# A second, denser order of the edge slots (416 columns instead of 496) for the attention sum

**Trace summary.** The page is one execution under the profiler, slowest core; times in us unless marked ns, Lnnn a source line. Parts: engine busy times, 40 slices in busy tenths (PEclk is TensorE's granted clock), DMA queues, the critical chain, the costliest instruction groups (busy, mean ns, idle before and its releaser), DMA issues. The chain is left out here.

```text
span 2929.9 us, 49224 instructions
## 1 busy us (share of the span) xinstructions
PE 2310.0 (79%) x14159; PEld 1766.3 (60%) x14160; DVE 1748.2 (60%) x5315; ACT 771.8 (26%) x2031; POOL 853.8 (29%) x873
## 2 busy tenths in 40 slices
PE   6777788669998998997299973677788787148996
PEld 3211333248887887886199942566666665047993
DVE  7999999853332232223744457577777775864334
ACT  0388677331111110002233331111111110133331
POOL 0000000030001000000255511677777774214550
PEclk7699999889999999996599966698888886558996
DMA  3000122143333333323522220411111138011224
GB/s 73 1 1 1 60 94 94 50 129 109 102 107 112 93 101 114 102 79 117 169 66 72 71 101 11 144 30 29 30 29 30 29 27 21 4 41 56 69 67 144
DMA packets 194415, 203.66 MB, mean 70 GB/s; under 512 B 45850, under 2 KB 162414, under 8 KB 194264
## 3 DMA queue, kind: packets, MB, share of 16 engines
q1 hardware_dynamic: 158520, 130.75, 14.6%
q0 software_dynamic: 32864, 65.77, 10.9%
q10 hardware_dynamic: 2880, 5.24, 0.5%
HBM read 139.55 MB, written 61.63 MB: 69 GB/s over the span
## 5 line engine op out<-in xcount | busy, mean ns | idle before, releaser
L1049 PE MATMUL ps<-big 128*128 128x256 bf16 (+1 forms) x5625 | 638.4, 274 | 18.7 <-DMA big<-convs_held 18.7
L1049 PEld LDWEIGHTS ps<-big 128*128 128x128 f16 x5625 | 552.0, 98 | 94.1 <-DMA big<-convs_held 19.5
L1853 POOL DMA_INDIRECT gat_sum_msg<-gat_table,gat_sum_idx x496 | 470.2, 948 | 227.6 <-issue 149.1
L1887 PE MATMUL ps<-big,gat_sum_hot 128*128 128x260 f32 x992 | 321.6, 479 | 122.5 <-DVE big L1943 122.2
L1887 PEld LDWEIGHTS ps<-big,gat_sum_hot 128*128 128x128 f32 x992 | 217.1, 236 | 203.3 <-DVE big L1943 168.6
L1943 DVE TENSOR_TENSOR big<-big,ps 128x260 f32 x496 | 210.9, 425 | 72.6 <-issue 37.8
L802 PE MATMUL ps<-big 128*128 128x400 f16 x992 | 210.5, 337 | 35.8 <-DVE big L772 21.8
L1596 PEld LDWEIGHTS ps<-moe_experts_x_t,moe_experts_w 128*128 128x128 f32 x1920 | 227.5, 195 | 5.0 <-issue 2.0
L1596 PE MATMUL ps<-moe_experts_x_t,moe_experts_w 128*128 128x128 f32 x1920 | 228.1, 278 | 1.2 <-DVE moe_experts_x_t L1548 1.2
L1607 PE MATMUL ps<-big,moe_experts_hid_t 128*128 x960 | 217.8, 380 | 3.5 <-ACT moe_experts_hid_t L1534 3.5
L774 DVE TENSOR_SCALAR big<-iota_h,slots_number 128x800 f16<-128x800 f16 x496 | 212.3, 428 | 0.0
(11 more groups left out here) (339 smaller groups left out, 3212.6 us busy)
## 6 DMA issues: line engine op xcount, KB each, us to landing
big<-counts SPq DMA_DIRECT2D x120, 480.0 KB, 5.0
counts<-big SPq DMA_DIRECT2D x100, 200.0 KB, 1.9
big<-in_L_ffn_w SPq DMA_DIRECT2D x8, 2048.0 KB, 14.4
pieces<-big POOLq DMA_DIRECT2D x75, 192.0 KB, 2.8
big<-in_L_ffn_W SPq DMA_DIRECT2D x4, 2048.0 KB
gat_sum_msg<-gat_table,gat_sum_idx POOLq DMA_INDIRECT x496, 2.4
big<-y_table SPq DMA_DIRECT2D x28, 256.0 KB, 8.4
xn_table<-moe_gate_xn SPq DMA_DIRECT2D x50, 128.0 KB, 1.7
```

The lines of the kernel that those rows point to most:

```text
L1049: last = pe.matmul(sums[u % 2][:, 0:width], adj[:, jj % 2, w, i * P:(i + 1) * P], part[:, n % 2, q, w, 0:width], start=(w == 0 and q == 0) ...
L1853: pool.indirect_dma_start(out=msg[:, g, c, :], out_offset=None, in_=table[:, :], in_offset=bass.IndirectOffsetOnAxis(ap=idx[:, g, c:c + 1] ...
L1887: pe.matmul(sums[c], hot[:, g, c, :], val[:, g % 2, c, :], start=True, stop=True).then_inc(summed, 1)
```

**Old kernel.**

| quantity | value |
|---|---|
| median of the runs | 2930.86 us |
| the profiled execution's own time | 2931.61 us |
| its span in the profile | 2929.9 us |
| granted TensorE clock, mean | 0.855 |
| TensorE busy | 2310.0 us (79%) |
| VectorE busy | 1748.2 us (60%) |
| ScalarE busy | 771.8 us (26%) |
| GpSimd busy | 853.8 us (29%), 873 instructions |

**Task.**

```python
x = x + _L0_gnn_ref(_layernorm(x), ...)      # three graph convolutions over the edges
x = x + _L0_ffn_ref(_layernorm(x), ...)      # mixture of 16 experts
x = x + _L1_gnn_ref(_layernorm(x), ..., edge_index)
x = x + _L1_ffn_ref(_layernorm(x), ...)      # mixture of 8 experts

def _L1_gnn_ref(h, W, Wl, Wr, b, edge_index):
    x = h @ W
    el, er = x @ Wl.T, x @ Wr.T
    e = jnp.exp(jax.nn.leaky_relu(el[src] + er[dst], negative_slope=0.2))
    rowsum = jax.ops.segment_sum(e, src, num_segments=N)
    w = e / jnp.maximum(rowsum, EPS)[src]
    heads = [segment_sum(w[:, hd:hd + 1] * x[dst], src, num_segments=N) for hd in range(H)]
    return jax.nn.elu(jnp.stack(heads, axis=1) + b).reshape(N, ...)
```

**Change tried.** A new phase `regroup` between `degrees` and `convolutions` stores the slots of the first order, packed into one word each (`dst_slot` x 256 + `dst_local`), to a DRAM table, and works out for each slot of a second order, padded for the 25 windows only (416 columns), where its word lies. GpSimd gathers these words, one column of 128 in each of 416 gathers, about a third of them in each layer of `convolutions`. The stores of the pieces move from GpSimd's queue to ScalarE's. After the last layer VectorE unpacks the words. `gat_sum` runs over 416 columns.

```diff
+EG = -(-((EDGES + TILES * P) // P) // 8) * 8
 # place_edges
+            link(dve.tensor_copy(k.cols[B, 0:1], inc[:, EM - 1:EM]))
+            link(dve.tensor_copy(k.cols[B, 1:2], count))
+            link(dve.tensor_copy(k.cols[B, 2:3], base))
-            link(dve.tensor_scalar(k.win_src[:], win_ps, float(TILES - 1), None, ALU.min))
-            pe.matmul(win_ps, third, past, start=True, stop=True)
...
+def regroup(k, order, edges):
+            # gpsimd
+            pool.iota(slot[:], pattern=[[P, EG]], base=0, channel_multiplier=1, ...).then_inc(numbered, 1)
+            # sync
+            sp.wait_ge(packed, 1)
+            sp.dma_start(edges.rearrange("(p c) o -> p (c o)", p=P), both[:]).then_inc(stored, 16)
+            sp.wait_ge(stored, 16)
+            # tensor
+            for g in range(GROUPS):
+                last = pe.matmul(cols_ps[:, g, 0:3], k.ident[B, g:BUCKETS:GROUPS], k.cols[B, :], start=True, stop=True)
+            last.then_inc(spread, 1)
+            pe.wait_ge(counted, 1)
+            pe.matmul(ends_ps[:, 0:1], k.before[w, w], chunks[:], start=True, stop=True)
+            pe.matmul(ends_ps[:, 1:2], k.upto[w, w], chunks[:], start=True, stop=True).then_inc(placed, 1)
+            pe.wait_ge(hot_ready, 1)
+            pe.wait_ge(valued, 2)
+            for i, j in enumerate(drawing):
+                if i >= 5:
+                    pe.wait_ge(used, i - 4)
+                pe.matmul(bank_of(i), rows[:, j, :], hot[:], start=True, stop=True).then_inc(drawn, 1)
+            pe.matmul(win_ps, number[:], hot[:], start=True, stop=True).then_inc(windowed, 1)
+            # vector
+            dve.scalar_tensor_tensor(both[:], k.dst_slot[:], 256.0, k.dst_local[:, 0:EC], ALU.mult, ALU.add).then_inc(packed, 1)
...
+            dve.wait_ge(numbered, 1)
+            for g in range(GROUPS - 1):
+                dve.wait_ge(drawn, 2 * g + 1)
+                dve.tensor_tensor(over[:], slot[:], bank_of(2 * g), ALU.is_ge).then_inc(used, 1)
+                dve.wait_ge(used, 2 * g + 1)
+                dve.wait_ge(drawn, 2 * g + 2)
+                dve.tensor_tensor(over[:], over[:], bank_of(2 * g + 1), ALU.mult).then_inc(used, 1)
+                dve.wait_ge(used, 2 * g + 2)
+                link(dve.tensor_tensor(at[:], slot[:] if g == 0 else at[:], over[:], ALU.add))
+            dve.wait_ge(drawn, 7)
+            link(dve.tensor_tensor(order.at[:], at[:], bank_of(6), ALU.add))
+            dve.wait_ge(drawn, 8)
+            link(dve.tensor_tensor(order.valid[:], slot[:], bank_of(7), ALU.is_lt))
+            link(dve.tensor_scalar(lane[:], order.at[:], 127, None, ALU.bitwise_and))
+            link(dve.tensor_scalar(order.at[:], order.at[:], 7, None, ALU.logical_shift_right))
+            link(dve.scalar_tensor_tensor(order.at[:], lane[:], float(EC), order.at[:], ALU.mult, ALU.add))
+            dve.wait_ge(windowed, 1)
+            link(dve.tensor_copy(k.win_src[:], win_ps))
 # convolutions, gpsimd
             for n in range(LAYERS):
-                for t in range(TILES):
-                    pool.wait_ge(parts_ready, n * TILES + t + 1)
-                    pool.dma_start(kept_rows[t], part[:, n % 2, :, t, 0:D]).then_inc(kept, 16)
                 pool.wait_ge(kept, 16 * TILES * (n + 1))
...
                 pool.wait_ge(aliased, 16 * (n + 1))
+                for c in range(n * EG // LAYERS, (n + 1) * EG // LAYERS):
+                    pool.indirect_dma_start(out=slots.packed[:, c:c + 1], out_offset=None, in_=edges[:, :],
+                                            in_offset=bass.IndirectOffsetOnAxis(ap=slots.at[:, c:c + 1], axis=0)
+                                            ).then_inc(fetched_edges, 16)
 # convolutions, scalar: keep(d - 3) after first(d - 1) for layer 0, keep(TILES + u) after second(TILES + u) later
+            def keep(d):
+                n, t = d // TILES, d % TILES
+                act.wait_ge(parts_ready, d + 1)
+                act.dma_start(kept_rows[t], part[:, n % 2, :, t, 0:D]).then_inc(kept, 16)
 # convolutions, vector, at the end
             dve.wait_ge(added, TILES)
+            low = slots.at[:]
+            dve.wait_ge(fetched_edges, 16 * EG)
+            link(dve.tensor_scalar(low, slots.packed[:], 255, None, ALU.bitwise_and))
+            link(dve.tensor_tensor(k.dst_local[:, 0:EG], low, slots.valid[:], ALU.mult))
+            link(dve.tensor_scalar(k.dst_slot[:, 0:EG], slots.packed[:], 8, None, ALU.logical_shift_right))
 # gat_sum, each engine
-            run(pool, EC // G, Q, body)
+            run(pool, EG // G, Q, body)
```

More of the change, by code:

```diff
@@ L152, in allocate @@
     k.dst_local = sb("dst_local", [P, EC + 8])
-    k.win_src = sb("win_src", [1, EC], I32)
+    k.win_src = sb("win_src", [1, EG], I32)
+    k.cols = sb("cols", [P, 3])
     k.slot_low = sb("slot_low", [P, max(C0, C1)], I32)
@@ L585, in place_edges @@
         ranks = [ps[0:EP, 1 + j, 0:EM] for j in range(2)]
-        owner_ps, win_ps, group_ps = ps[0:1, 3, 0:EC], ps[0:1, 4, 0:EC], ps[:, 5, 0:EC]
+        owner_ps, group_ps = ps[0:1, 3, 0:EC], ps[:, 5, 0:EC]
         base_ps, ends_ps, row_ps = ps[B, 6, 0:1], ps[B, 6, 1:2], ps[0:1, 6, 64:64 + BUCKETS]
@@ L620, in _ @@
             dve.tensor_scalar(count, count_i[B, :], 1.0, None, ALU.max).then_inc(counted, 1)
+            link(dve.tensor_copy(k.cols[B, 0:1], inc[:, EM - 1:EM]))
+            dve.wait_ge(counted, 1)
+            link(dve.tensor_copy(k.cols[B, 1:2], count))
             link(dve.tensor_tensor(inc, inc, sum_t, ALU.subtract))
@@ L915, in _, with __init__, sb @@
             last.then_inc(listed, 1)
-def convolutions(k, alias, counts, pieces, weights, biases, loaded):
+class Order:
+    def __init__(self, k, ctx):
+        def sb(n, shape, dt=F32):
+            return ctx.enter_context(k.nc.sbuf_tensor(f"order_{n}", shape, dt))
+        self.at, self.valid, self.packed = sb("at", [P, EG], I32), sb("valid", [P, EG]), sb("packed", [P, EG], I32)
+def regroup(k, order, edges):
+    nc, ps = k.nc, k.ps
+    ctx, sem, sb = phase(k, "regroup")
+    with ctx:
+        chain, numbered, packed, stored, spread, counted, placed, hot_ready, valued, drawn, used, windowed = (
+            sem(n) for n in ("chain", "numbered", "packed", "stored", "spread", "counted", "placed", "hot_ready", "valued",
+                             "drawn", "used", "windowed"))
+        slot, both = sb("slot", [P, EG]), sb("both", [P, EC], I32)
+        cols, total, pad = sb("cols", [TILES, GROUPS, 4]), sb("total", [TILES, GROUPS]), sb("pad", [TILES, GROUPS])
+        zero, chunks_i, chunks = sb("zero", [TILES, GROUPS]), sb("chunks_i", [TILES, 1], I32), sb("chunks", [TILES, 1])
+        ends, start, number = sb("ends", [TILES, 2]), sb("start", [TILES, 1]), sb("number", [TILES, 1])
+        values, rows = sb("values", [TILES, 8]), sb("rows", [TILES, 8, P])
+        hot, over = sb("hot", [TILES, EG]), sb("over", [P, EG])
+        at, lane = sb("at_f", [P, EG]), sb("lane", [P, EG], I32)
+        cols_ps = ps[0:TILES, 0, 0:4 * GROUPS].rearrange("p (g j) -> p g j", j=4)
+        ends_ps, win_ps = ps[0:TILES, 1, 0:2], ps[0:1, 2, 0:EG]
+        drawing = [1, 5, 2, 6, 3, 7, 0, 4]
+        bank_of = lambda i: ps[:, 3 + i % 5, 0:EG]
+        block = ctx.enter_context(nc.Block())
+        @block.gpsimd
+        def _(pool):
+            pool.iota(slot[:], pattern=[[P, EG]], base=0, channel_multiplier=1,
+                      allow_small_or_imprecise_dtypes=True).then_inc(numbered, 1)
+        @block.sync
+        def _(sp):
+            sp.wait_ge(packed, 1)
+            sp.dma_start(edges.rearrange("(p c) o -> p (c o)", p=P), both[:]).then_inc(stored, 16)
+            sp.wait_ge(stored, 16)
+        @block.tensor
+        def _(pe):
+            B = slice(0, BUCKETS)
+            for g in range(GROUPS):
+                last = pe.matmul(cols_ps[:, g, 0:3], k.ident[B, g:BUCKETS:GROUPS], k.cols[B, :], start=True, stop=True)
+            last.then_inc(spread, 1)
+            pe.wait_ge(counted, 1)
+            w = slice(0, TILES)
+            pe.matmul(ends_ps[:, 0:1], k.before[w, w], chunks[:], start=True, stop=True)
[7 more added lines that the diff above has]
+            pe.matmul(win_ps, number[:], hot[:], start=True, stop=True).then_inc(windowed, 1)
+        @block.vector
+        def _(dve):
+            link = Chain(dve, chain)
+            dve.scalar_tensor_tensor(both[:], k.dst_slot[:], 256.0, k.dst_local[:, 0:EC], ALU.mult, ALU.add).then_inc(packed, 1)
+            link(dve.memset(zero[:], 0.0))
+            link(dve.tensor_copy(number[:], k.place[0:TILES, 0, 1:2]))
+            dve.wait_ge(spread, 1)
+            link(dve.tensor_copy(cols[:, :, 0:3], cols_ps[:, :, 0:3]))
+            link(dve.tensor_tensor_scan(total[:], cols[:, :, 0], zero[:], 0.0, ALU.add, ALU.add))
+            link(dve.tensor_scalar(chunks_i[:], total[:, GROUPS - 1:GROUPS], 127.0, None, ALU.add))
+            link(dve.tensor_scalar(chunks_i[:], chunks_i[:], 7, None, ALU.logical_shift_right))
```

(34 more changed lines are left out.)

**Effect.**

| quantity | before | after |
|---|---|---|
| median | 2930.85 us | 2824.85 us |
| span of the profiled execution | 2929.9 us | 2823.0 us |
| first to last addition of the attention sum | 1872.9 to 2502.8 us | 1891.6 to 2397.9 us |
| GpSimd busy | 853.8 us | 1114.2 us |

A forecast was written before the change was run, and what follows sets the result against it. The attention sum was priced at 1.25 us a column, whichever of GpSimd, TensorE or VectorE leads; TensorE was taken to bound the convolutions. 2931 - 100 + 21 + 2 + 3 = 2857 us, range 2843 to 2880.

The forecast's parts named there:

- The bound of the attention sum: Attention sum: a column costs 1.25 us, with the leading engine among GpSimd, TensorE and VectorE left open.
- The columns: Attention sum: going from 496 to 416 columns takes off 80 x 1.25 = 100 us.
- The new phase: Added in front of the convolutions, alone on the path: estimated to add 21 us.
- nine wide matmuls: In the new phase: nine float32 matmuls of 416 columns, 0.75 to 1.5 us each, 7 to 14 us.
- The closing steps: Three added steps of about 0.4 us, with their waits 2 us.
- The hidden gathers: Convolutions: 139 word gathers per layer at 1.25 us, 173 us, should hide inside a layer of about 240 us.
- contention: Convolutions: word gathers against VectorE and the count loads, plus the stores moved to ScalarE, add 3 us.
- The strongest way to end slower: Convolutions: word gathers beside count loads take 2.0 us each, three layers add 114 us, ending at 2971 us; slower 0.04.

**Why the prediction was wrong: the columns that went were priced at the steady stretch.**

**The bound of the attention sum** was left open: "whichever of the three leads". It is GpSimd's issue of gathers. In the steady stretch a gather takes 0.95 us and the next begins 0.30 us later, 1.25 us, without a pause for anyone; 240 gathers fill the 300 us, while TensorE is busy 78.6 and VectorE 74.4 us of 100 (2200 to 2300 us). This is read from the trace; no run made a gather's issue cheaper. The pace is the same before and after.

**The columns: this step failed.** "All of its engines lose the same share, so I take off 80 x 1.25 = 100 us" priced the lost columns at the mean of the full ones. The additions became 123.6 us shorter (629.9 to 506.3 us). The first order fills 441 of its 496 columns, and of the 80 that went, 43 were empty. All slots of the 55 empty ones point at row 0 of the table, and 128 reads of one row in a gather are slow: the DMA engines went from 15 to 90% busy and the pace fell from 1.25 to 1.67 us a column. A gather's rows come in 16 packets of eight rows, and one such packet took 1.51 us, more than the 1.25 us between two issues, so here the DMA engines set the pace and no longer GpSimd. That is the main cause of the surplus (23.6 of some 33 us, and enough alone to leave the range), shown three ways. With only the row numbers of the 55 empty columns made different, the kernel before took 2907.75 us and not 2932.73 (its time beside these runs), 25 us less, its additions 22.7 us. With 48 of the empty columns left out it took 2851.75 us, 81 us less, where 48 x 1.25 are 60. With 110 full columns in the middle of the changed kernel's sum pointed at row 0, the additions took 42.8 us longer and the DMA share was 0.9 there. The steady price of 100 us and these 23 us make the measured 123.6. The rows that would have told it are the DMA lines of the page before: three and eight tenths in two slices near the end of the sum, beside one in the others, with GB/s falling from 30 to 27 and 21; I had not asked why.

```profile
DMA  3000122143333333323522220411111138011224
GB/s 73 1 1 1 60 94 94 50 129 109 102 107 112 93 101 114 102 79 117 169 66 72 71 101 11 144 30 29 30 29 30 29 27 21 4 41 56 69 67 144
```

**The main cause of the whole gain** is the number of columns, 496 to 416, at 1.25 us and more each: the additions became 123.6 us shorter, and 106 us were left after the cost of the new phase. Leaving out 48 empty columns alone, without the second order, brings 81 us, but only for edges that leave them empty. The denser order proper brings the rest, about 23 us, net of its own cost.

**The new phase**: 21 us forecast; the convolutions start 19.4 us later. Its nine wide matmuls, forecast at 7 to 14 us, take 13.0: two instructions of 0.69 us for each, at the lower clock (granted clock 0.50 from 586 to 599 us, 1.2 GHz; in the 26 us before, TensorE had been busy for 2.3 us). VectorE follows them, and what comes before and after is small serial steps. The term held, but in part by luck. I had read 468 ns as one whole matmul of 260 columns, where the count of 481 for 240 columns shows that it is one of two instructions; and the 481 kept TensorE busy for 151.5 us, 0.31 us each, so their recorded durations overlap. Rightly read, a matmul of 260 columns took 0.63 us (151.5 / 240), and one of 416, scaled from it, is an estimated 1.0 us at that clock, not 0.75; the upper end of 14 us covered the 13.0.

**The closing steps**: 2 us forecast, 1.6 us measured.

**The hidden gathers**: forecast hidden in the layers, with 3 us for contention. They are: the three layers' large products start 18.9 us later and end 18.9 us later, with 416 gathers under them, so the term is zero or slightly negative. Each gather cost 1.25 us, as in the attention sum, though it moves 4-byte words and not 288-byte rows. In the first sweep over the nodes, where ScalarE is in the path and now also issues the stores, TensorE waited for it 25.0 us in 19 waits before (581 to 660 us) and 23.1 us in 17 after (600 to 680 us), so the stores show no cost there. With the stores put back on GpSimd the kernel took 2829.2 us (ratio 0.9645, against 0.964), so the move of the stores is not what hides the gathers.

**The strongest way to end slower**, gathers of 2.0 us beside the loads of the counts, did not come: they stayed at 1.25 us.

**What the trace shows of reading one row.** A packet of eight rows (2304 bytes) took 0.16 us (median, 1900 to 2380 us) in the steady stretch of the kernel before and 1.51 us in the slow one (2400 to 2480 us), while the rate fell from 30 to 22 GB/s. The Trainium skill, HBM Reference, Latency, gives 0.2 us for an access on average and 2 us at high load. The two packet times lie near these figures, but a packet is eight reads and not one, and no run here shows whether this is that load. The Trainium skill, DMA: Bandwidth & Descriptors, Anatomy of one DMA, fits 2.0 us plus the bytes over 436 GB/s; for a gather of 128 x 288 bytes that is an estimate of 2.08 us. The trace comes near it for different rows (2.4 us from issue to landing) and not for one row: the first gather of an empty column (issued at 2391.6 us) landed in 3.5 us and the next two in 4.0 and 4.6, and 17.5 us were reached in the queue that had built up.

What stays open: why the reads of one row are slow (in the memory, or on the way to it), whether a row other than row 0 does the same, and how many different rows are enough. None of these was tried. The last 2 us, in the stages behind the sum, and the 1.8 us between the convolutions and the sum were not traced to a cause.

**What to carry to other kernels.**

Before a loop's share is multiplied by the mean of its steady stretch, look at the stretch that will be cut: padding is not average work, and here it was a third dearer than real work. Give padding slots of a gather different, harmless rows and not all row 0, and where it is known before the loop how many columns hold work, run it over no more. Work with a fixed price of issue (a gather per 1.25 us) can be moved whole onto an engine that is idle while another bounds the stage; check that it fits each stage, then count it as free.

**What the runs showed of the hardware that I had not expected.**

- A gather of 128 reads of one 288-byte row (row 0 of the table, the only one tried) keeps the DMA engines at 0.88 to 0.91 busy and holds the pace at 1.67 to 1.71 us a gather, against 0.15 to 0.19 and 1.25 us for different rows. It does so at the end of a loop and in its middle alike.
- GpSimd's price of a gather of 128 items does not depend on their size here: 944 ns and a gap of 0.30 us for 4 bytes and for 288 bytes.
